# Matmuls of constants into idle banks at three waits of TensorE

**Profiler page.** One profiled execution on the slowest core, in us unless ns is written; L12 is line 12 of the kernel. 1 busy time (PEld: TensorE's weight loads), 2 busy tenths in 40 slices (PEclk: granted clock), 3 DMA queues, 4 the chain that ended last, 5 costly groups with the idle time before them and its releaser, 6 DMA issues. The chain is left out here.

```text
span 848.4 us, 24519 instructions
## 1 busy us (share of the span) xinstructions
PE 569.4 (67%) x10042; PEld 416.8 (49%) x10042; DVE 404.0 (48%) x1372; ACT 346.7 (41%) x803; POOL 246.3 (29%) x297
## 2 busy tenths in 40 slices
PE   4997656654677678328887886279287888644970
PEld 2446545644334433225555554269145656534970
DVE  2657632231121652763162644446457667543645
ACT  1345200100233244125555654157157876513533
POOL 1001602980000000042131425427401131572652
PEclk9998875595588589558999999579689998856995
DMA  8920000000000000068000000031593000002113
GB/s 189 154 48 3 5 5 4 5 4 5 3 2 3 2 1 0 0 237 335 2 2 1 2 14 13 22 89 46 173 380 135 2 1 2 14 23 71 55 38 99
DMA packets 48846, 46.38 MB, mean 55 GB/s; under 512 B 24512, under 2 KB 41216, under 8 KB 48736
## 3 DMA queue, kind: packets, MB, share of 16 engines
q1 hardware_dynamic: 44704, 37.99, 16.3%
q0 software_dynamic: 2496, 5.13, 1.8%
q10 hardware_dynamic: 1536, 1.69, 0.7%
HBM read 20.68 MB, written 24.11 MB: 53 GB/s over the span
## 5 line engine op out<-in xcount | busy, mean ns | idle before, releaser
L1169 ACT ACTIVATE attn_probs<-psum,attn_bound 128x768 f32<-128x768 f32 x64 | 56.2, 898 | 50.9 <-PE psum L1023 50.9
L400 PE MATMUL psum<-mixer_br,mixer_at 32*32 32x64 f32 (+1 forms) x2560 | 46.2, 233 | 30.6 <-issue 30.6
L400 PEld LDWEIGHTS psum<-mixer_br,mixer_at 32*32 32x32 f32 x2560 | 41.8, 126 | 33.6 <-issue 33.6
L1709 POOL DMA_INDIRECT expert_out<-y_all,moe_row x46 | 44.9, 975 | 38.6 <-DVE y_all L1848 27.4
L1734 PE MATMUL psum<-moe_x_t,moe_w_now 128*128 128x128 f32 x368 | 52.6, 289 | 0.2 <-DVE moe_x_t L1829 0.2
L2142 ACT ACTIVATE attn_scores<-attn_scores,attn_minus_top 128x128 f32<-128x128 f32 (+1 forms) x128 | 47.9, 454 | 6.1 <-DVE attn_minus_top L2364 6.1
L1734 PEld LDWEIGHTS psum<-moe_x_t,moe_w_now 128*128 128x128 f32 x368 | 47.6, 202 | 1.1 <-DVE moe_x_t L1829 0.6
L2359 DVE CUSTOM_DVE_ANT_0 attn_scores<-psum,attn_params_decay 128x128 f32<-128x128 f32 (+1 forms) x128 | 37.9, 351 | 17.8 <-PE psum L1984 17.7
L1748 PE MATMUL psum<-weights_w,moe_hid 128*128 x276 | 38.4, 276 | 0.9 <-DVE y_all L1848 0.9
L2136 ACT COPY attn_probs_t<-psum 128x384 f32<-128x384 f32 x64 | 27.5, 480 | 25.9 <-PE psum L1994 25.9
L578 POOL TENSOR_TENSOR mixer_work<-v_t 128x512 f32<-128x512 f32 x4 | 4.2, 1040 | 109.2 <-PE psum L469 109.2
(11 more groups left out here) (420 smaller groups left out, 1525.6 us busy)
## 6 DMA issues: line engine op xcount, KB each, us to landing
sorted<-empty SPq DMA_DIRECT2D x18, 967.5 KB, 14.0
project_tri<-taps_padded SPq DMA_DIRECT2D x4, 1024.0 KB, 16.1
weights_w<-experts_W SPq DMA_DIRECT2D x2, 2048.0 KB, 9.6
moe_x_all<-sorted SPq DMA_DIRECT2D x46, 64.5 KB, 1.9
x_all<-x SPq DMA_DIRECT2D x4, 256.0 KB, 6.7
x_all<-expert_out SPq DMA_DIRECT2D x4, 256.0 KB, 3.8
res_all<-expert_out SPq DMA_DIRECT2D x4, 256.0 KB, 3.5
out<-x_all SPq DMA_DIRECT2D x4, 256.0 KB, 2.3
```

What stands on the lines that cost most here:

```text
L400: last = nc.tensor.matmul(level(b)[hs, n, cols], at[hs, b * SCH + n, :], br[hs, b * SCH + n, cols], start=True, stop=True)
L1169: nc.scalar.activation(probs[:, N % SLOTS, :, :], psum[:, 2 * (N % 2):2 * (N % 2) + 2, 0:SC], ACT.Exp, bias=bound[:, 2:3], scale=float(HD0 ...
L1709: nc.gpsimd.indirect_dma_start(slots_out, bass.IndirectOffsetOnAxis(ap=row[:, j:j + 1], axis=0), y_all[:, j, :], None).then_inc(y_out, 16)
```

**Old kernel.**

| | us |
|---|---|
| median of 3 runs | 854.38 |
| lowest, highest | 845.31, 856.63 |
| the profiled execution's own time | 850.22 |
| its span in the trace | 848.4 |

**Task.**

```python
top1 = argmax(h @ Wr + br)                 # one of 8 experts a token
u    = h @ W1[top1] + b1[top1]             # layer 0: 512 wide, u1 * sigmoid(u2); layer 1: 512 wide, relu
y    = act(u) @ W2[top1] + b2[top1]        # back to width 128
x    = norm(x + y)                         # layer 1 scales y by the router's probability
```

**Patch.** TensorE gets a helper that multiplies the identity with the first 512 columns of the constants into a bank that nobody reads, f32, 128x128 by 128x512. It is called with 3 behind the last rank of either attention, with 1 at the head of either expert block, and with 5 in the second attention behind its first matmul. No semaphore is added or moved.

```diff
@@ layer 0 attention, TensorE @@
                         if here(g + 1) and n == 15:
                             turn_queries(g + 1, 3)
+                weights.keep_busy(banks[0], 3)
                 weights.load_owners(pe, mybir.EngineType.PE)
@@ class of the expert weights @@
+    def keep_busy(self, bank, times):
+
+        for _ in range(times):
+            self.nc.tensor.matmul(bank[:, :], self.m.c("ident"), self.m.cst[:, 0:512], start=True, stop=True)
+
     def load_owners(self, program, engine):
@@ experts, TensorE @@
+                weights.keep_busy(banks[7], 1)
                 turn_tokens(0)
                 for j in range(SLOT_TILES + 2):
@@ layer 1 attention, TensorE @@
                 nc.tensor.matmul(side_bank[:, 0:P], beta_rep[:, :], wo[:, :], start=True, stop=True).then_inc(ready, 1)
+                weights.keep_busy(banks[0], 5)
                 for g in range(-1, GROUPS + 3):
```

**Outcome.** Run time went down by 0.52%.

| | us |
|---|---|
| before, median of 20 runs | 851.57 (845.28 to 856.63) |
| after, median of 20 runs | 846.89 (840.06 to 853.53) |
| ratio | 0.9948, 95% interval 0.9923 to 0.9972 |
| the profiled execution's own time, and its span | 853.53, 851.7 |

What follows compares the result with a forecast made beforehand. Around the added matmuls latency was taken to bound the kernel, with TensorE waiting for data and then starting at half clock. Terms -1.8 + 1.0 - 0.6, about -1.5 us, gave 853 us from 854.4, range 845 to 859.

Steps and rivals of the forecast that it cites:

- Owner reads: Expert loops: TensorE reads its owners some 3 us later, behind the three constants; charged 0.5 us per loop, 1.0 in all.
- The clock held through the gap to the experts: Expert heads: clock held up until first tokens moves each loop forward at most 1.7 us; half credited, 0.9 per loop.
- the first lift: Head of each expert loop: the first eight-matmul lift runs at full clock instead of half, saving 0.94 us.
- The five in the second attention: Second attention's head: five matmuls end 1.5 us after first tokens, then save 2.8; net 1.3, perhaps half passed on.
- The strongest way to the other side: Clock stays low under constants; five delay second attention 4.3 us, 3 us owner reads become visible twice: about 863 us.

**Why the prediction's sign and range were right, and which of its terms were not.**

The main cause of the gain is that TensorE is kept busy with wide matmuls just before real work comes, so that its clock is at 2.4 GHz earlier. It rose 1.6 to 2.0 us behind the first transpose of the second expert loop with the single matmul ahead of it and 4.8 to 5.4 us without, and 4.2 to 4.9 us behind the matmul that opens the second attention (L2079) with the five and 11.5 to 13.1 us without. With the same thirteen matmuls cut from 512 columns to 8 the kernel took 851.3 us against 850.8 before (ratio 1.0009, 0.9984 to 1.0034), while the change has 0.9948 (0.9923 to 0.9972) in its first comparison and 0.9989 (0.9962 to 1.0016) in a second, 3.1 us by the means of all runs.

The forecast was 853 us, about 1.5 us faster than 854.4 (its own terms add up to 1.4), in a range of 845 to 859; measured were 846.89, and 4.7 us between the medians. The sign held. That the number fell into the range says little: its 14 us are more than the 11 us over which the old kernel's runs spread and nine times the forecast gain, and the 854.4 it started from was the median of three runs, where twenty gave 851.57. The gain was forecast too small, and the terms were off as follows.

**Owner reads, charged with 0.5 us per loop: failed.** The prediction let TensorE read the expert owners behind the three constants, some 3 us later, and charged 1.0 us in all. They were not read later. In the two traces of the change the owner table of layer 0 was ready at 551.8 and 545.3, TensorE's read began at 551.8 and 545.4, and the constants ran on until 552.6 and 547.2; in layer 1 it was the same (read from 768.4 and 760.4, constants until 769.9 and 762.0). From the last rank to the block's start it was 10.09 us before and 10.09 and 10.10 with the change, and at the second place 11.54 us before and 11.54 and 11.65 after; this start comes 3.1 us behind the end of GpSimd's last scatter of layer 0 (551.2 to 554.2 before, 555.4 to 558.5 after). Without the charge the forecast gain would have been 2.4 us. The traces show 2.4 us from the last rank of layer 0 to the end (mean of 304.25 before and 306.11 with the narrow matmuls, less the mean of 303.32 and 302.30 with the change), but 1.4 us against the one trace of the kernel before, so the match is in part chance.

**The clock held through the gap to the experts, 0.9 us per loop: the size nearly held, the mechanism failed.** The three constants do raise the clock in the gap, but in both traces of the whole change it fell in the same gap, 2.4 and 3.8 us before the first transpose of the first loop and 5.0 and 4.8 us before that of the second. With the threes left out the second loop stayed as short (61.12 us from its last rank, 61.02 and 61.32 with them) and the kernel at 0.9963 (0.9938 to 0.9987) of the time before. What gains is the single matmul at the block's head: it fills 2 us in which TensorE would wait for the first tokens, at half clock, and the rise comes 1.6 to 2.0 us behind the first transpose of the second loop instead of 4.8 to 5.4. With it gone from both expert blocks the kernel was at 0.9999 (0.9973 to 1.0026), and the second loop took 61.99 us. It is worth 0.8 us there: 61.0 to 61.3 us in four traces with it, 61.8 to 62.0 in four without. The prediction had counted the first lift (0.94 us) as the main saving; it is swallowed, since the third tile's DMA comes 3.3 to 3.6 us behind the first transpose either way, and the saving is the second lift (1.61 to 1.92 us without the single matmul, 1.06 with it). In the first loop means differ by 0.6 us, not clear of the spread.

**The five in the second attention, net 1.3 us at the head, half of it passed on: mis-sized.** The prediction had the five end 8.2 us behind the start of L2079's matmul (606.6 - 605.8 + 7.4), hold the first transposes back by 1.5 us and save 2.8 us behind them. They ended 6.8 to 7.2 us behind it, and the first transposes began 7.3 us behind it on average, against 7.0 in the three traces without the five: a delay of 0.3 us. From there to the first scores it took 4.1 us instead of 6.3, a saving of 2.2. So the head gained 1.9 us (13.3 to 11.4), and the stage up to the last rank passed on 1.2 of them (154.2 to 153.0), where 0.6 was forecast. With the five alone the kernel was at 0.9982 (0.9956 to 1.0008) of the time before.

**The strongest way to the other side, no rise under the constants and owner reads made visible: did not happen.** In all five traces with the five the clock rose while they ran, and the reads came no later. (Its terms, 4.3 us and twice 3 us on 854.4, give 864.7 and not the 863 that it names.)

What stays open is the difference of the first comparison (4.7 us) and the 2.4 us in the traces. The 544 us ahead of the first constants are the same code in every kernel, and took 539.4 to 548.4 us in the eight traces, more than the whole effect; the second comparison, with 1.6 us between the means, speaks for sampling, and nothing in a trace for a further gain. How much of the gain is the single matmuls' stays open too. The traces show 0.8 us in the second loop and 0.6 us in the first, the latter not clear of the spread, and net 1.2 us for the five. The timed runs put more on the single ones: the four comparisons with them gave 0.9948, 0.9963, 0.9963 and 0.9989, the three without full-width ones 0.9982, 0.9999 and 1.0009.

**What to carry to other kernels.**

When TensorE must wait a few microseconds for data and its granted clock is at 0.5, filler matmuls are worth what the first real work behind the wait saves at full clock, less what another wait there (here the third tile's DMA) takes back; put them right ahead of that work, as three of them with an idle gap of 5 to 6 us behind them gained nothing. Try the same instructions at 8 columns as a control, since a gain of half a per cent is small enough to have another cause. With executions that spread over 10 us, compare the changed parts trace by trace: 0.8 us was clear in eight traces of one loop, while the intervals of a dozen timed runs were some 4 us wide.

**What the runs showed of the hardware.**

The clock can fall just as work begins: in the change's first trace it fell at 558.0, half a microsecond ahead of TensorE's start, and stayed at 1.2 GHz until about 568.3 though TensorE was busy for 7.16 of the 8.00 us from 560.5 on. Before, with nothing in the gap, it rose 4.6 us behind the first transpose; in the other kernels without a full-width single matmul, 7.5 to 9.7 us. So the moment of the rise differs by as much as 5 us between kernels for the same expert work; whether this is chance or comes from what differs between the kernels was not tried. The two traces of the change itself have 7.8 and 6.5 us. The Trainium skill ("TensorE: Matmul & The Clock Gate", Part 1) says that the point of the rise varies between runs of one kernel, and these two agree with it. Here it moves the first loop by more than the filler does (52.65 to 54.85 us in four traces without a full-width single matmul).

A register read of TensorE did not wait for the matmuls issued ahead of it: with three 128x512 matmuls in front, the read of the owners began within 0.1 us of the table's being ready, 0.8 us before the last of them ended in the first trace of the change (551.8 and 552.6) and 1.9 us before in the second (545.4 and 547.2). It took 2.3 us with them as without.

One low stretch in the middle of a stage that TensorE only partly bounds, with the granted clock at 0.66 over 5 us, went with 1.2 us on that stage (141.8 against 140.6 us, means of five and three traces). That it is the cause was not tried.
